# A different order for the work of ScalarE, VectorE, SP and TensorE's leaf units up to and in the convolution

### What is the reference?

```python
# x (32, 64, 1024); every stage runs on all of it
def L0_cond(x, condition, weights):                  # a 64x64 mix of the channels, chosen per sample
    return jnp.einsum('bct,bcd->bdt', x, weights[condition])
def L0_ffn(x, qweight, scale, zero, bias):           # 6-bit codes, 4 in 3 words
    return jnp.einsum('bsk,nk->bsn', x, (unpack6(qweight) - zero) * scale) + bias
def L1_cond(u, length, log_dt, C, log_A_real, A_imag, D):
    mask = (arange(L) < length[:, None])             # causal convolution over time, one kernel per channel
    u_m = u * mask[:, None, :]
    P = (A * dt)[:, :, None] * arange(L)             # A = -exp(log_A_real) + 1j A_imag
    K = 2 * einsum('hn,hnl->hl', Cs, exp(P)).real
    y = irfft(rfft(u_m, 2 * L) * rfft(K, 2 * L))[..., :L] + u_m * D[:, None]
    return y * mask[:, None, :]
def L1_ffn(x, qweight, lut4, lut8, bias):            # weights looked up by 4-bit and 8-bit codes
    mask = norm(x, axis=-1) > 64.0
    y_l, y_h = x @ lookup(lut4, codes4).T, x @ lookup(lut8, codes8).T
    return where(mask[..., None], y_h, y_l) + bias
x = x + L0_ffn(L0_cond(x, itok1, L0_cond_weights), ...)
x = x + L1_ffn(L1_cond(x, itok2, ...), ...)
```

### What was edited?

The order of the work is altered on four engines, and how finely it is cut; what is computed stays. Up to and in the convolution 37 units stand where 38 stood; 26 of them still stand ahead of the convolution, but tiles 8 to 11 have 3 units behind them instead of 6, and tiles 12 to 15 have 9 instead of 6. In the convolution units may stand inside a group of channels (places m and n). The angles' three fractions become single steps behind tiles 6 and 7, the damping stands at tile 8, ScalarE's `dampings` and `wave` at tile 8 instead of 9, and its copies of the kernels ahead of the stores of tile 12 instead of behind them. The masks (`masked`) get counts for each tile, and the first group of the convolution waits for them one by one. SP loads the constants, a piece of the table and the first codes ahead of the first quad, ScalarE issues `load_direct(2)` before its first activations of the chain, and VectorE unpacks codes 0 and 1 earlier. Some spreads come one unit earlier, `spread(4)` with the unit itself.

```diff
-MIX_AFTER, TURN_AFTER = {4: 2, 6: 3}, {5: 2, 7: 3}
-
-X1M_AT = {5: (0, 1), 6: (2, 3), 7: (4, 5), 8: (6, 7), 9: (8, 9)} | {n: (n,) for n in range(10, NT)}
+MIX_AFTER = {3: 2, 6: 3}
+TURN_AFTER = {5: 2, 7: 3}
+UNITS_UP_TO_TILES = (3, 2, 1, 1, 1)
+UNITS_AFTER_TILE = (0, 0, 2, 0, 1, 1, 0, 2, 0, 1, 0, 2, 1, 4, 2, 2)
+UNITS_IN_CONV = ((0, 1, 2, 0), (0, 0, 1, 1), (0, 1, 2, 0), (0, 0, 1, 2))
+MASKS_AHEAD = (0, 0, 0, 0, 0, 0, 0, 1, 0, 0, 1, 0, 0, 0, 0, 0)
+MASKS_BEHIND = (0, 0, 0, 0, 0, 0, 2, 3, 3, 0, 0, 1, 0, 3, 0, 2)
+ANGLES = (5, 0)
+ROUNDED = ((6, 1), (7, 0), (7, 1))
+DAMPED = (8, 0)
+WEIGHTED = (10, 1)
+WAVE_AFTER = 8
 KERNELS_AT = 12
+FIRST_SPREAD_AT = 6
+LATE = (3, 5, 6, 7, 8, 9, 10)
+MATCH_BEHIND = (0, 0, 2, 4, 0, 0, 0, 0, 0, 0, 0)
+SPREAD_BEHIND = (0, 0, 4, 4, 0, 0, 2, 2, 2, 2, 2)
+FOURS_AT = 2
+STORE_FOURS_AT = 2
+LOW_WORDS_AT = (5, 6)
 RAWS = (0, 2, 1, 3)
 SLOT = (0, 2, 3, 1)
-EARLY = 6
...
-    AFTER = {"start": 3, "mix0": 1, "turn0": 3, "mix1": 1}
-    AFTER |= {f"ffn{n}": (0, 0, 1, 1, 1, 1, 0, 2, 2, 1, 2, 1, 2, 1, 2, 1)[n] for n in range(NT)}
-    AFTER |= {f"conv{q}{h}": 1 if h == "a" else 2 for q in range(GROUPS) for h in "ab"}
+    AFTER = dict(zip(("start", "mix0", "turn0", "mix1", "turn1"), UNITS_UP_TO_TILES))
+    AFTER |= {f"ffn{n}": UNITS_AFTER_TILE[n] for n in range(NT)}
+    AFTER |= {f"conv{q}{h}": UNITS_IN_CONV[q]["mnab".index(h)] for q in range(GROUPS) for h in "mnab"}
     AFTER |= {f"out{o}{l}{h}": 1 for o in range(2) for l in range(2) for h in "ab"}
...
+            sp.dma_start(const_all[:], ins["const_all"]).then_inc(ld_const, 16)
+            sp.dma_start(lut_rest[:, LUT_PIECES[1]], ins["lut"][:, LUT_PIECES[1]]).then_inc(ld_lut1, 16)
+            load_raw(0)
             load_quad(0)
-            sp.dma_start(lut_rest[:, LUT_PIECES[1]], ins["lut"][:, LUT_PIECES[1]]).then_inc(ld_lut1, 16)
-            sp.dma_start(const_all[:], ins["const_all"]).then_inc(ld_const, 16)
-            load_raw(0)
             load_quad(1)
             load_raw(2)
+            load_raw(1)
             load_xt(0)
-            load_raw(1)
             load_raw(3)
             load_xt(1)
             load_quad(2)
...
 
-            store(0)
-            exps()
-            store(1)
-            store(2)
-            rows_of_h(0)
+            bias0 = chan0[:, 2 * KT:3 * KT]
             act.wait_ge(ld_lut1, 16)
             halve(1)
-            high_of_h(0)
+            store(0)
+            store(1)
+            load_direct(2)
+            exps()
+            rows_of_h(0)
+            store(2)
             store(3)
-            load_direct(2)
-            load_hi(2)
             next_part(1, 1)
             store(4)
+            high_of_h(0)
             convert(0)
+            load_hi(2)
+            rows_of_h(1)
             store(5)
             next_part(1, 2)
             act.drain()
-            act.wait_ge(leaves, 4)
-            block_diag(2)
+            convert(1)
+            high_of_h(1)
             store(6)
-            rows_of_h(1)
-            high_of_h(1)
-            convert(1)
             store(7)
             sums_of_h(0)
-            bias0 = chan0[:, 2 * KT:3 * KT]
             act.wait_ge(masks_ok, 1)
             zero_points(0)
             zero_points(1)
+            act.wait_ge(leaves, 4)
+            block_diag(2)
             for n in range(NT):
+                if n == 2:
+                    convert(3)
+                if n == LOW_WORDS_AT[0]:
+                    load_lo(3)
                 if n in MIX_AFTER:
                     rows_of_h(MIX_AFTER[n])
                 if n in TURN_AFTER:
                     high_of_h(TURN_AFTER[n])
-                if n == 2:
-                    convert(3)
-                if n == 5:
-                    load_lo(3)
+                if n == LOW_WORDS_AT[1]:
+                    load_lo(4)
+                if n == 1:
+                    convert(2)
                 if n + 2 < NT and n not in (NT // 2 - 1, NT // 2 - 2):
                     zero_points(n + 2)
-                store_all(f"ffn{n}")
+                if n == WAVE_AFTER:
+                    dampings()
+                    wave()
                 if n == NT // 2 - 1:
                     sums_of_h(1)
                     zero_points(n + 1)
                     zero_points(n + 2)
+                if n == KERNELS_AT:
+                    copy_kernels()
+                if n == STORE_FOURS_AT:
+                    store_fours()
+                store_all(f"ffn{n}")
                 if n == 0:
                     block_diag(3)
-                if n == 1:
-                    convert(2)
-                if n == 3:
-                    store_fours()
-                if n == 5:
-                    load_lo(4)
-                if n == 9:
-                    dampings()
-                    wave()
-                if n == KERNELS_AT:
-                    copy_kernels()
             for q in range(GROUPS):
+                store_all(f"conv{q}m")
+                store_all(f"conv{q}n")
                 store_all(f"conv{q}a")
 
...
-            pe.wait_ge(x1m_ok, NT)
...
+                    if q == 0:
+                        pe.wait_ge(x1m_ok, KT + 1 + j)
...
+                    if j in (1, 3):
+                        units(f"conv{q}{'mn'[j // 2]}")
...
-                if t == (2 if c < EARLY else 0):
+                if t == MATCH_BEHIND[c]:
                     matches(c + 1)
 
-                if t == (4 if c < EARLY else 2):
-                    if t == 2:
+                if t == SPREAD_BEHIND[c]:
+                    if t <= MATCH_BEHIND[c] + 2:
                         dve.drain()
-                    if late:
+                    if late and c in LATE:
                         due[0] = c + 1
                     else:
                         spread(c + 1)
...
+            angles_of_waves()
+            matches(1, range(0, 3))
+            unit(0)
+            unit(1)
+            unit(2)
+            masks_and_zero_points()
+            matches(1, range(3, LOW))
+            dve.drain()
+            spread(1)
+            unit(3)
+            unpack(0)
             rest_of_lut(1, 1)
             unit(4)
-            unpack(0)
             unit(5)
             rest_of_lut(1, 2)
             low_of_h(0)
+            unpack(1)
             unit(6)
             matches(2, range(LOW))
-            unpack(1)
+            dve.drain()
             unit(7)
-
             low_of_h(1)
             spread(2)
 
@@ -1156,6 +1184,30 @@
                 x = x1t[:, k, :].rearrange("p (d b) -> p d b", b=B)[:, :, h * HB:(h + 1) * HB]
                 tt(x1m[:, :, k, h * HB:(h + 1) * HB], x,
                    mask_in[:, k, h * HB:(h + 1) * HB].unsqueeze(1).to_broadcast([P, D, HB]), ALU.mult).then_inc(x1m_ok, 1)
+
+            masks_made = [0]
...
+            def masks(count):
+
+                if count:
+                    dve.drain()
+                for m in range(masks_made[0], masks_made[0] + count):
+                    if m == 0:
+                        dve.wait_ge(mix_mm, 3)
+                    masked(m)
+                masks_made[0] += count
+
+            def chain(place):
+
+                if place == ANGLES:
+                    long_angles()
+                for i in range(3):
+                    if place == ROUNDED[i]:
+                        fraction_of_wave(i)
+                if place == DAMPED:
+                    damping()
+                if place == WEIGHTED:
+                    long_and_short()
 
             for n, (h, k) in enumerate(TILES):
 
@@ -1165,37 +1217,25 @@
                 stt(x, ps[:, 2 + n % 2, 0:HR].rearrange("p (b d) -> p b d", d=D), scale0[:, k:k + 1], x,
                     ALU.mult, ALU.add).then_inc(x1_ok, 1)
                 spread_due()
+                chain((n, 0))
+                if n == FOURS_AT:
+                    four_bits()
+                    four_bits_all()
+                masks(MASKS_AHEAD[n])
                 if n in TURN_AFTER:
                     low_of_h(TURN_AFTER[n])
-                if n in (0, 1):
-                    unpack(n + 2)
-                if n == NT - 1:
-                    dve.drain()
-                    masked(n)
                 units(f"ffn{n}", late=True)
-                if n == 2:
-                    four_bits()
-                    four_bits_all()
-                if n == 7:
-                    long_angles()
-                if n == 8:
-                    short_angles()
-                if n == 6:
+                if n == FIRST_SPREAD_AT:
                     matches(DIRECT)
                     dve.drain()
                     spread(DIRECT)
-                if n == 10:
-                    long_and_short()
-                if n == 5:
-                    dve.wait_ge(mix_mm, 3)
-                if n in X1M_AT and n < NT - 1:
-                    dve.drain()
-                for m in X1M_AT.get(n, ()) if n < NT - 1 else ():
-                    masked(m)
+                chain((n, 1))
```

(59 more changed lines are left out.)

### What did one profiled run look like?

How to read it: one execution, slowest core, us unless ns; L and a number is a source line. 1 busy time by engine, 2 the same in 40 slices (tenths; PEclk the granted TensorE clock), 3 DMA queues, 4 the chain that set the end, 5 groups by cost and what they waited for, 6 DMA issues and landing times.

```text
span 285.7 us, 9334 instructions; the slowest of 8 cores (274.8 to 285.7 us)
## 1 busy us (share of the span) xinstructions
PE 231.9 (81%) x4138; PEld 187.7 (66%) x4138; DVE 172.5 (60%) x380; ACT 95.8 (34%) x219; POOL 46.0 (16%) x63
## 2 busy tenths in 40 slices
PE   4687494899979519699742997999999978999995
PEld 4656453896669519699740383575748857888885
DVE  4788839598488975877874054292665994332012
ACT  2738634663354405433310026133436301012000
POOL 1027000330212100202000000600000960006000
PEclk9999968899997958869895797999999995999999
DMA  7999999983552001003398892291100000101001
GB/s 193 311 305 330 273 286 337 268 250 92 103 162 60 23 0 57 3 23 63 70 207 195 183 310 47 44 277 38 60 2 2 2 2 0 39 2 39 0 37 38
DMA packets 31048, 33.83 MB, mean 118 GB/s; under 512 B 1920, under 2 KB 26768, under 8 KB 30880
## 3 DMA queue, kind: packets, MB, share of 16 engines
q1 hardware_dynamic: 24192, 24.49, 30.0%
q10 hardware_dynamic: 6816, 8.75, 11.6%
HBM read 31.06 MB, written 2.17 MB: 116 GB/s over the span
## 4 chain that ended last, share of the span: by engine, by line
PE 42%; DVE 19%; DMA 14%; ACT 8%; issue 6%; DVEq 6%; ACTq 2%; SPq 2%; POOL 0%; POOLq 0%
PE ps L874 13%; PE ps L841 13%; PE ps L720 10%; DMA lo_direct<-in_lo 5%; DMA strips<-kpad 5%; DVE ps L970 4%; DVEq L969 3%; DVE y_sb L1213 3%; DVE onehot L952 3%; PE ps L807 2%; DMA four_dram<-front 2%; ACT bd L491 2%; DVE lo_direct L934 2%; SPq L325 1%; PE ps L850 1%
## 5 line engine op out<-in xcount | busy, mean ns | idle before, releaser
L720 PE MATMUL ps<-bd,onehot 128*128 128x36 bf16 x3072 | 85.3, 180 | 26.0 <-issue 19.1
L720 PEld LDWEIGHTS ps<-bd,onehot 128*128 128x128 fp8e4 x3072 | 82.2, 97 | 33.5 <-issue 28.7
L970 DVE COPY_PREDICATED ps<-hi_words,ps 128x384 f32<-128x384 uint8 (+1 forms) x132 | 50.9, 388 | 26.1 <-PE ps L720 19.1
L558 ACT ACTIVATE w<-ps 128x96 f32<-128x96 f32 (+1 forms) x88 | 16.8, 244 | 134.3 <-DVE ps L970 134.2
L874 PE MATMUL ps<-xc,w_hi 128*128 128x512 f32 (+1 forms) x144 | 43.7, 383 | 0.5 <-DVE xc L1218 0.5
L807 PE MATMUL ps<-ht,q_t 128*128 128x256 f32 x256 | 39.6, 313 | 5.3 <-ACT q_t L525 3.1
L841 PE MATMUL ps<-strips,x1m 128*32 128x512 f32 (+3 forms) x336 | 36.0, 542 | 9.3 <-DMA strips<-kpad 9.3
L807 PEld LDWEIGHTS ps<-ht,q_t 128*128 128x128 f32 x256 | 36.4, 217 | 6.7 <-ACT q_t L525 3.3
L874 PEld LDWEIGHTS ps<-xc,w_hi 128*128 128x128 f32 x144 | 26.9, 195 | 5.7 <-DVE xc L1218 1.0
L841 PEld LDWEIGHTS ps<-strips,x1m 128*32 128x32 f32 x336 | 12.6, 119 | 26.8 <-issue 25.7
L426 POOL TENSOR_TENSOR w_lo<-w,w_hi 128x1024 fp32r<-128x1024 f32 x8 | 19.1, 2421 | 68.1 <-ACT w_hi L584 68.1
(11 more groups left out here) (127 smaller groups left out, 202.5 us busy)
## 6 DMA issues: line engine op xcount, KB each, us to landing
strips<-kpad SPq DMA_DIRECT2D x14, 512.0 KB, 8.8
xin<-in_x SPq DMA_DIRECT2D x8, 512.0 KB, 15.6
w<-in_x SPq DMA_DIRECT2D x8, 512.0 KB, 11.5
q_raw<-in_q SPq DMA_DIRECT2D x4, 768.0 KB, 18.8
lo_direct<-in_lo ACTq DMA_DIRECT2D x2, 960.0 KB, 14.4
lo_words<-in_lo_top ACTq DMA_DIRECT2D x8, 192.0 KB, 3.5
lo_words<-four_dram ACTq DMA_DIRECT2D x8, 192.0 KB, 4.7
hi_words<-in_hi ACTq DMA_DIRECT2D x10, 144.0 KB, 4.4
```

Of the source, the lines that this page charges most:

```text
L558: last = a.activation(w1[:, l, t:t + 2, s], view[:, :, :, leaf], ACT.Copy)
L720: last = mm(ps[:, 4 + 2 * u + i, k * GO * LW:(k + 1) * GO * LW], onehot[c % 2][:, k, t + i, :], bd[c % 2][:, part, k, :], start=(part == 0 ...
L970: last = v.copy_predicated(view[:, :, :, 0:w], masks[:, l].unsqueeze(3).to_broadcast([P, 2, k, w]), view[:, :, :, w:2 * w])
```

### How fast was the old version?

| | before |
|---|---|
| time, median of 3 runs | 287.99 us (286.28 to 289.39) |
| profiled execution: its own time / span of the slowest core | 287.52 us / 285.7 us |
| spans of the 8 cores | 274.8 to 285.7 us |
| PE busy | 231.9 us (81%) |
| PEld busy | 187.7 us (66%) |
| DVE busy | 172.5 us (60%) |
| ACT busy | 95.8 us (34%) |
| POOL busy | 46.0 us (16%) |
| DMA | 33.83 MB, mean 118 GB/s |

### What was expected?

TensorE works 231.9 us of a 285.7 us span, so only its idle time can be won, mostly ahead of the convolution. 9 + 3.5 + 1 = 13.5 us, less 1 us for new waits, gave 275.5 us, range 268 to 284.

### What happened to the run time?

The kernel now needs 6.3% less time.

The changed kernel takes 273.8 us (median of 5 runs, 268.82 to 274.53) instead of 287.8 us (median of 5, 286.28 to 289.39). The ratio is 0.937, with a 95% interval of 0.930 to 0.945: 6.3% faster. The ratio leaves out the executions that took clearly longer than the others of their kernel, three of the five of the changed one, while the medians hold all of them, so the ratio is the better measure. The profiled execution took 268.82 us; its slowest core, core 4, has a span of 267.0 us, and the eight spans lie between 257.8 and 267.0 us.

The account below looks back on a forecast made before the run.

Parts of the forecast that it names:

- The kernels' product comes at 111 to 113 us, 9 us earlier: Ahead of the convolution: fewer picks and earlier fractions on VectorE bring the kernels' product from 120.95 to 111 to 113 us.
- The copies ahead of the stores and one pick fewer: 3 to 4 us more: Behind the kernels' product: copies no longer wait behind two stores, one pick instead of two precedes the addition; 3 to 4 us.
- The strips are there at 142, TensorE too, and the convolution starts about 13 us earlier: Convolution's start, 155.67 us before: strips there at about 142, TensorE ready at about 141, so both meet.
- three units of 1.8 us: Between the kernels and the convolution: three more units, about 6 us, fill the 9.27 us TensorE waited for strips.
- 1 us for new waits: Deduction from the summed gain of 13.5 us: 1 us lost to waits that the change newly makes.
- The front gains 1 us: Kernel's front: the 15.41 us load issued earlier and codes unpacked earlier, against the first quad loaded later; 1 us counted.
- In and behind the convolution TensorE is nearly full, and I count nothing: Convolution and what follows: TensorE is nearly full there and one unit moves behind the convolution; no gain counted.

### Why was the prediction right in the time and wrong in three of its steps?

The main cause of the measured gain is the place of the leaf units. With all units back at their old places, and everything else of the change kept, the kernel was only 1.7% faster than before (ratio 0.983, 0.972 to 0.994) instead of 6.3% (0.937, 0.930 to 0.945): the places carry 4.6 of the 6.3 points. A leaf unit is one piece of the making of the looked-up weights: 72 matmuls on TensorE, a pick on VectorE and a store by ScalarE. Their places act at two points. Three units fewer ahead of tile 12 bring the kernels' chain forward, which set the start of the convolution: with these places alone undone the kernels' product came 9.9 us and the convolution 4.8 us later in the mean over the cores, and each core waited for strips. And the new places in the convolution take away a wait of 3 us in the last product, together with the low clock behind it: with these alone undone the wait was back on all eight cores, the last product took 61.8 us instead of 58.4, though with a unit fewer, and the kernel's ratio was 0.956 instead of 0.937.

Point by point:

- *The kernels' product comes at 111 to 113 us, 9 us earlier.* The mechanism was right: VectorE was nearly full ahead of it, busy for 8.42 of the 9.22 us that TensorE stood idle, and three picks and the lumped fractions stood in the way. On the slowest core it came at 111.03 instead of 120.95 us. In the mean over the cores it gained more, 13.3 us (119.6 to 106.3). Of these 9.9 are the units and 2.3 the chain in pieces, each undone alone.
- *The copies ahead of the stores and one pick fewer: 3 to 4 us more.* Too much. From the product to the store of the kernels 11.4 us passed before and 9.4 now, in the mean: 2.0 us.
- *The strips are there at 142, TensorE too, and the convolution starts about 13 us earlier.* It starts 9.2 us earlier in the mean (150.2 to 140.9), and at 146.32 instead of 155.67 us on the slowest core. The step failed in what stands between the product and the convolution: 34.6 us pass there instead of 30.6. The wait for strips went from 6.7 to 0.2 us, and three units of 1.8 us came in, 5.4 us, as forecast. But TensorE also stood still inside units there for 5.1 us, where 1.8 us of such idle time had been, and the forecast had at most its 1 us for new waits. The other 1.9 us were not looked into. As far as the traces show, TensorE waits in these stops for its own instructions (last section). With the places of the units behind the tiles undone, such idle time was 0.6 us.
- *The front gains 1 us.* This step failed. The loads put ahead of the first quad, constants, a piece of the table and codes, made TensorE wait 10.71 us for that quad on the slowest core; mixing began 7.3 us and tile 0 2.5 us later in the mean. The load of low bits that had stood on the chain that ended last with 15.41 us did leave it. With the old front put back, tile 0 came 1.6 us earlier and the convolution 3 us, but the kernel took 0.945 (0.938 to 0.952) of the time before, which can't be told from 0.937: TensorE then stood still for 4.6 us instead of 1.4 inside units in the convolution.
- *In and behind the convolution TensorE is nearly full, and I count nothing.* This step failed, and by most: 8.5 of the 17.8 us that the mean span fell were won there, 4.9 in the convolution and 3.6 in the last product. 1.8 us of the first are a unit that moved to the last product, so the last product gained 5.4 us for its own work. There busy shares of 8.82 and 8.11 of 10 us hid a wait of 3.06 us for ScalarE's store, and a clock of 0.66 in the 10 us in which it ended. The other 3.1 us, in the convolution, are not shown to come from the places there: 0.8 us are fewer of the stops inside units (2.2 before, 1.4 after), and with all of these places new the convolution took 58.9 to 64.0 us, depending on what else was undone. With the old places and GpSimd's work put off, which only takes the wait away, the mean span of the profiled execution was 262.9 us beside the changed kernel's 262.3.

The forecast of the time is in part luck. 12.5 us were forecast and 14.0 lie between the medians, but the ratio of 0.937, the better measure, makes it 18 us, and the mean span fell by 17.8. So the gain was forecast by some 5 us too small: the convolution's start, with all terms ahead of it, was to come 12.5 us earlier by the sum and came 9.2, and the 8.5 us won behind it were put at nothing.

Why the last product waited. The unit in question writes to the place in PSUM that the unit two before it had used, so it must wait until VectorE has picked that one and ScalarE has stored it. In VectorE's order the last one-hot stood ahead of that pick: its last operation began at 234.72 us, the picks at 234.99, the store at 236.35, and the unit started at 236.89. VectorE made that one-hot while GpSimd made four subtractions (`w_lo`). Alone the seven operations take 1.97 us; beside GpSimd they took 8.37, and the mask work ahead of them 2.22 instead of 0.37 us. With GpSimd held back until the one-hot was done, and the old places in the convolution, they took 0.37 and 1.97 us, the wait was gone on all eight cores, and the last product took 57.3 us instead of 61.8. The change removed the wait in another way: it left GpSimd's subtractions where they were (the seven operations still take 6.17 us) but gave it more time before TensorE needed the place. Before, on core 5, TensorE came to that unit 14.0 us into the last product and the place was free only after 16.9; after the change, on core 4, the same unit starts 17.7 us in, and the place was free after 15.2. The timelines of core 4 (one-hot, store and unit):

```profile
212.43 6.17 DVE L972 TENSOR_SCALAR onehot<-lo_words 128x768 uint16<-128x768 uint16 x7
```

```profile
220.14 0.39 ACT L573 ACTIVATE w<-ps 128x96 f32<-128x96 f32 x2 [8.16 <-DVE ps L990]
```

```profile
223.00 1.97 PE L737 MATMUL ps<-bd,onehot 128*128 128x36 bf16 x72
```

That one unit's place alone decides it, as I first thought, is wrong: with one unit put back behind the last group of the convolution, but the other new places kept, the last product had no wait for a store either.

The subtractions take 9.68 us / 4 = 2.42 us each. Of the seven one-hot operations on core 5, three took 2.39, 2.51 and 2.56 us and the other four 0.35 each, overlapping a little, so that a free one costs 1.97 / 7 = 0.28 us. So VectorE got one operation in for each subtraction: 3 x 2.42 + 4 x 0.28 = 8.4 us, and 8.37 us were measured. The Trainium skill, "SBUF — State Buffer", section "SBUF: two separate sides", has it that VectorE, in its two-port modes or with two inputs in SBUF, and GpSimd contend for a shared port pair, which is locked for a whole instruction and not divided. The trace agrees in that VectorE waited for whole subtractions; no run shows in which mode its operations ran. VectorE's picks, whose data lie in PSUM, kept their 1.34 us for three beside these subtractions.

The low clock came with the wait, which lasted from 233.83 to 236.89 us: the granted clock was 1.00 from 225 to 235 us and 0.66 from 235 to 245. The Trainium skill, "TensorE: Matmul & The Clock Gate", section "What's actually happening", has it that the gate passes half of the pulses when the array was idle; the granted clock of this trace has just these two levels, 0.5 and 1.

What stays open: why the load of the strips on the slowest core took 19.57 us instead of 14.36, where the last 2.3 us won in the convolution come from, why the two halves of the places cost so much more together than apart, and how much of the gain the places of the spreads and masks make, which were not undone apart from the rest. (Of the spreads, those for the chunks 5 and 6 stand two units earlier in the change, not one, and that for chunk 5, not 4, right behind its unit.) With everything but the units' places kept, 1.7% of gain was left for them, the chain and the front together.

### What carries over to other kernels?

Where one long chain ends in a load that the next stage waits for, move filler work from ahead of the chain's end to behind it, where it fills the wait, here 3.5 to 9.4 us for strips on each core. Count what fills it as work too: the stage then starts when the filler is done, and here the filler met stops of its own, 5.1 us inside the units beside the loads. And read the waits of a stage that looks nearly full one by one, with the clock behind them, on all cores: a wait of 3 us stood at the same place on all eight, and it came from GpSimd work beside VectorE operations that stood ahead of a pick and a store.

### What did the runs show of the hardware that I had not expected?

VectorE's operations from SBUF to SBUF beside GpSimd's subtractions took 8.37 us for seven instead of 1.97; the subtractions themselves took 9.68 us for four beside them and 9.39 alone. It is VectorE that pays.

TensorE stopped inside a unit, between matmuls that wait for nothing, at the same place in the program on all eight cores: before the change, 17 matmuls ahead of the end of a unit behind the first group of the convolution, for 1.32 to 3.05 us. The profile names no releaser ("issue"), but the traces tell more. The page lists a DMA queue of the kind "instruction" with 32 packets and 0.52 MB, 16 KB each, for TensorE's 8276 matmuls and weight loads, so one packet for some 256 of them. Counted in matmuls and weight loads, the stops inside units stand at 3747, 4003, 4258, 4511, 4767 and 5022 in the changed kernel and in the one with the old front: steps of 253 to 256. The stop named above, before the change, stands at 5022 too. And before the change, on each of the eight cores, TensorE went on 1.31 to 1.53 us after the end of a packet of that queue. So it is nearly certain that TensorE had run out of instructions there, though no row of the profile says so. In the 3 us ahead of these eight stops the share of the DMA engines was 0.73 or more, the strips' loads among them; that these hold up the packets is likely, but no run changed the one and left the rest. The longest such stop seen was 5.34 us, on core 7 of the changed kernel ahead of the convolution.
